# A fused cross-attention, self-attention and expert layer: how the averaged character rows get their transposed copy, and the order of three steps at the loop's entry

**Profiler page.** The page is one execution under the profiler, slowest core; times in us unless marked ns, Lnnn a source line. Parts: engine busy times, 40 slices in busy tenths (PEclk is TensorE's granted clock), DMA queues, the critical chain, the costliest instruction groups (busy, mean ns, idle before and its releaser), DMA issues.

```text
span 1212.2 us, 16043 instructions
## 1 busy us (share of the span) xinstructions
PE 1065.7 (88%) x6382; PEld 729.4 (60%) x6382; DVE 602.1 (50%) x894; ACT 388.4 (32%) x594; POOL 3.5 (0%) x20
## 2 busy tenths in 40 slices
PE   8989999999999999999999999999875666556656
PEld 8768878888888888888765747664422222222223
DVE  2368878878878878878753265221211111111111
ACT  1245546546546546556432163100100000000000
POOL 1000000000000000000000000000000000000000
PEclk9989999999999999999999999999999888899899
DMA  9157989978877787787739215999999999999996
GB/s 359 52 183 279 320 297 343 331 275 293 276 276 279 276 294 271 268 307 268 281 123 405 84 57 209 412 427 426 363 428 427 428 429 427 429 428 428 427 428 280
DMA packets 89823, 381.44 MB, mean 315 GB/s; under 512 B 5568, under 2 KB 5696, under 8 KB 72768
## 3 DMA queue, kind: packets, MB, share of 16 engines
q1 hardware_dynamic: 89792, 381.00, 81.0%
HBM read 355.29 MB, written 25.69 MB: 314 GB/s over the span
## 4 chain that ended last, share of the span: by engine, by line
PE 68%; DMA 27%; DVE 3%; ACT 1%; issue 1%; SPq 0%; DVEq 0%
DMA wd<-in_r_down 24%; PE ps L577 7%; PE ps L579 7%; PE ps L578 7%; PE ps L590 6%; PE ps L592 6%; PE ps L591 6%; PE ps L957 3%; PE ps L880 3%; PE ps L550 2%; PE ps L563 2%; PE ps L932 2%; PE ps L967 2%; PE ps L938 2%; PE ps L901 1%; PE ps L914 1%
## 5 line engine op out<-in xcount | busy, mean ns | idle before, releaser
L577 PE MATMUL ps<-ctt_hi,q_hi 128*128 128x512 f32 x392 | 155.9, 398 | 5.4 <-DVE ctt_lo L1240 5.4
L578 PE MATMUL ps<-ctt_lo,q_hi 128*128 128x512 f32 x392 | 155.5, 397 | 0.0
L579 PE MATMUL ps<-ctt_hi,q_lo 128*128 128x512 f32 x392 | 155.5, 397 | 0.0
L590 PE MATMUL ps<-nat_hi,pt_hi 128*128 128x512 f32 x368 | 145.6, 396 | 1.5 <-DVE pt_lo L1250 1.5
L592 PE MATMUL ps<-nat_hi,pt_lo 128*128 128x512 f32 x368 | 145.8, 396 | 0.0
L591 PE MATMUL ps<-nat_lo,pt_hi 128*128 128x512 f32 x368 | 144.7, 393 | 0.0
L1557 DVE TENSOR_TENSOR hh<-sg,ps 128x256 f32<-128x256 f32 x32 | 13.5, 422 | 248.9 <-PE ps L938 248.9
L957 PE MATMUL ps<-wd,hh_t 128*32 128x512 f32 x512 | 78.4, 739 | 63.7 <-DMA wd<-in_r_down 58.6
L1011 ACT ACTIVATE nat_hi<-nat 128x2048 fp32r<-128x2048 f32 x48 | 91.9, 1916 | 83.4 <-DMA nat<-in_ctx_rows 83.4
L1240 DVE TENSOR_TENSOR ctt_lo<-ctt,ctt_hi 128x2048 fp32r<-128x2048 f32 x49 | 111.1, 2290 | 14.3 <-ACT ctt_hi L1007 14.1
L1245 DVE TENSOR_TENSOR nat_lo<-nat,nat_hi 128x2048 fp32r<-128x2048 f32 x48 | 109.9, 2289 | 6.7 <-ACT nat_hi L1011 4.6
(11 more groups left out here) (273 smaller groups left out, 1284.0 us busy)
## 6 DMA issues: line engine op xcount, KB each, us to landing
wu<-in_r_up SPq DMA_DIRECT2D x32, 2048.0 KB, 41.7
wd<-in_r_down SPq DMA_DIRECT2D x32, 2048.0 KB, 40.4
wg<-in_r_gate SPq DMA_DIRECT2D x31, 2048.0 KB, 39.2
ctt<-in_ctx_t SPq DMA_DIRECT2D x49, 1024.0 KB, 7.9
nat<-in_ctx_rows SPq DMA_DIRECT2D x48, 1024.0 KB, 7.4
strips<-turned SPq DMA_DIRECT2D x96, 256.0 KB, 5.8
pt<-strips SPq DMA_DIRECT2D x24, 1024.0 KB, 4.8
w_gate<-in_w_g_t SPq DMA_DIRECT2D x2, 1024.0 KB, 12.2
```

Source lines behind the costliest of these rows:

```text
L577: mm(o, qh, ctt_hi[par][:, c, :], start=(c == 0), stop=False)
L578: mm(o, qh, ctt_lo[par][:, c, :], start=False, stop=False)
L579: last = mm(o, ql, ctt_hi[par][:, c, :], start=False, stop=(c == HC - 1))
L590: mm(o, p_hi[:, w, :], n_hi[:, t, :], start=(first and t == 0), stop=False)
```

**Timings so far.**

- Time, median of 3: 1214.19 us (1212.7 to 1215.1)
- The profiled execution, its own time: 1214.05 us
- Its span in the profile: 1212.2 us
- Busy: PE, DVE, ACT: 88%, 50%, 32% of the span
- Chain that ended last: PE 68%, DMA 27%, DVE 3%, ACT 1%
- TensorE waited for the low column parts (DVE): 5.4 us, once
- TensorE waited for the low probabilities (DVE): 1.5 us, once
- TensorE waited for expert weights (DMA), `wd` and `wu`: 58.6 us and 37.4 us

**Task.**

```python
def xattn(char_emb, subword_emb, ...):          # 256 rows, 25088 rows, width 512
    Q_char = _linear(char_emb, Wq_c, bq_c)
    K_sub, V_sub = _linear(subword_emb, Wk_s, bk_s), _linear(subword_emb, Wv_s, bv_s)
    char2sub = softmax(Q_char @ K_sub.T * scale) @ V_sub
    Q_sub = _linear(subword_emb, Wq_s, bq_s)
    K_char, V_char = _linear(char_emb, Wk_c, bk_c), _linear(char_emb, Wv_c, bv_c)
    sub2char = softmax(Q_sub @ K_char.T * scale) @ V_char
    sub2char = _interp_linear(sub2char, 256)    # each output row averages two rows of 25088
    gate = sigmoid(concat([char2sub, sub2char]) @ Wg.T + bg)
    return gate * char2sub + (1 - gate) * sub2char

x = x + xattn(layernorm(x), ctx_1024, ...)
x = x + attention(layernorm(x), ...)            # 16 heads
x = x + experts(layernorm(x), ...)              # shared expert + 32 routed experts, top 1
```

**Patch.** TensorE no longer makes the columns of `s2c` by a second product of 16 matmuls; it makes `s2c` first, and transposes it (8 transposes) after the scores of block 2. The first turn of TensorE's loop is written out for that. ACT copies `s2c` out of PSUM after it has split the columns of blocks 2 and 3, not before. DVE copies `s2c_t` out of PSUM inside its first pair, behind the low parts of those columns. The sync engine stores and reloads the first strips (`spread(0)`) ahead of its wait for the `s2c` product and of the load of row block 1.

```diff
@@ sync engine
             load_columns(3, 1)
+            spread(0)
             sp.wait_ge(s["s2c_in_psum"], 1)
             load_rows(1, nat[1], nat_loaded[1])
-            spread(0)
@@ TensorE
             pe.wait_ge(s["pavgt_ready"], 1)
-            out = by_chunk(4)
-            for o in range(HC):
-                for c in range(QT):
-                    last = mm(out[:, o, :], vc[:, c, o * P:(o + 1) * P], pavg_t[:, c, :], start=(c == 0), stop=(c == QT - 1))
-            last.then_inc(s["s2ct_in_psum"], 1)
             for t in range(QT):
                 for c in range(QT):
                     last = mm(ps[:, 6 + t, :], pavg_t[:, c, t * P:(t + 1) * P], vc[:, c, :], start=(c == 0), stop=(c == QT - 1))
             last.then_inc(s["s2c_in_psum"], 1)
 
+            scores(2, 0)
             pe.wait_ge(s["s2c_ready"], 1)
-            with pe.Fori(1, NS) as u:
+            transposes(s2c, by_chunk(4), s["s2ct_in_psum"])
+            scores(3, 1)
+            for half in range(2):
+                pair_product(0, half)
+            with pe.Fori(2, NS) as u:
                 for half in range(2):
                     scores(u * 2 + half, half)
                 for half in range(2):
@@ ACT
             def pair(u, par, first=False):
                 columns_hi(u * 2 + 1, 1, u * 16 + 16)
+                if first:
+                    act.wait_ge(s["s2c_in_psum"], 1)
+                    act.activation(s2c[:, :, :], bank(6, 2), ACT.Copy).then_inc(s["s2c_ready"], 1)
                 rows_hi(u - 1, 0)
                 probs_hi(u - 1, 0)
@@
             exps(0, 0)
-            act.wait_ge(s["s2c_in_psum"], 1)
-            act.activation(s2c[:, :, :], bank(6, 2), ACT.Copy).then_inc(s["s2c_ready"], 1)
             columns_hi(2, 0, 32)
             pair(1, 1, first=True)
@@ DVE
                 columns_lo(u * 2 + 1, 1)
                 if sums:
                     accumulate(u - 2, par)
+                else:
+                    dve.wait_ge(s["s2ct_in_psum"], 1)
+                    dve.tensor_copy(s2c_t[:, :, :], bank(4, 2).rearrange("p b (h n) -> p (b h) n", n=NQ)
+                                    ).then_inc(s["s2ct_ready"], 1)
                 rows_lo(u * 2 - 2, nat[0], nat_hi[0], nat_lo[0])
                 block_max(u * 2, 0)
                 probs_lo(u * 2 - 2, 0)
@@
             for half in range(2):
                 turn(half, half)
-            dve.wait_ge(s["s2ct_in_psum"], 1)
-            dve.tensor_copy(s2c_t[:, :, :], bank(4, 2).rearrange("p b (h n) -> p (b h) n", n=NQ)).then_inc(s["s2ct_ready"], 1)
-
             pair(1, 1, sums=False)
```

**Forecast.** The prediction took a latency chain at the loop's entry, not TensorE's work, as the bound. An earlier start of 4.2 us, less 1.0 for transposes and 0.3 for waiting, gave 2.9 us, or 1211.3 us, range 1208.4 to 1214.0.

**After the run.** New time over old: 0.9967, so close to no change.

| | before | after |
|---|---|---|
| Time, median of 15 | 1214.19 us (1208.6 to 1217.3) | 1210.22 us (1206.59 to 1213.64) |
| Ratio after to before, 95% interval | | 0.9967 (0.9956 to 0.9979) |
| The profiled execution, its own time | 1214.05 us | 1208.44 us |
| Its span | 1212.2 us | 1206.7 us |

The change makes the kernel faster: 4.0 us by the medians. The profiled execution of after is quick even for this kernel, so the two spans, 5.5 us apart, overstate the change.

A forecast was written before the change was run, and what follows sets the result against it.

The forecast's parts named there:

- The scores start earlier because ACT is free at 71.5 us: Loop entry: column splitting starts at about 71.5 instead of 75.7, so TensorE starts block 2's scores 4.2 us earlier.
- Block 2's scores at the slow clock: Loop entry: TensorE still idles about 4.7 us, so the slow start stays; block 2's scores took 8.2 us before.
- Eight transposes: On TensorE, between block 2's scores and the first products: they add about 1 us.
- DVE behind the transposes: DVE waits for transposes until about 85.1, finishes at about 91.0; TensorE waits some 0.3 us for the first products.
- The strips sent earlier: Sync engine at the entry: strips leave about 2 us earlier without a row load ahead, so they are no limit.
- The gain survives the loop and the expert loads: Behind the entry: the loop waited on TensorE only 1.5 us, expert loads follow its progress; 2.9 us reach the end.
- the probabilities were to be there in time: Next round: block 3's maximum is taken only about 2 us earlier, not 3, yet probabilities should come in time.
- The forecast's slower case: Loop: shifted DVE order makes probabilities late by 0.2 us in each of 23 rounds, about 1215.9 us; slower 0.07.
- The slow clock did not last through block 3's scores: Entry case: slow clock lasts through block 3's scores, costing 2.6 us more, almost no gain left (1213.9 us).
- The better case: Entry case: the shorter idle stretch no longer drops TensorE's clock, winning 2.6 us more (1208.7 us).
- the removed product: Loop entry: taking 16 matmuls out of the chain ahead of block 2's scores removes 3.6 us from it.

**Why the prediction was right, and which of its terms were mis-sized.**

The prediction said 1211.3 us, in a range of 1208.4 to 1214.0, and faster; the kernel took 1210.22 us against 1214.19 (ratio 0.9967, interval 0.9956 to 0.9979).

**The main cause.** At the loop's entry ACT stood idle 3.28 us for a small product (s2c), copied it (about 0.95 us) and only then split the columns that TensorE's next scores needed. Now ACT splits those columns first. Counted from the 14 small matmuls that keep TensorE warm just ahead of the s2c product, the scores start 4.46 us earlier (at 8.98 instead of 13.44 us) and the loop's first product 4.05 us earlier (23.11 instead of 27.16). The medians moved by 4.0 us. With the old 16 matmuls put back and only the order kept new, the scores still started at 8.98 us and the kernel took 1207.52 us (ratio to before 0.9952, 0.9934 to 0.9970); that interval overlaps the whole change's, but its first product came 2.85 us sooner in the trace. So the order alone is enough for the gain; in the new order the matmuls taken out lay where TensorE would have been idle. With only ACT's old order put back (the s2c copy ahead of the columns) and the product still gone, the scores started 3.55 us earlier than before, the first product 2.04 us earlier, and the kernel took 1211.02 us (ratio 0.9981, 0.9964 to 0.9999). Each of the two parts shortens the same wait of ACT, and they do not add.

**The chain, term by term.**

- The scores start earlier because ACT is free at 71.5 us: forecast 4.2 us. By the times in the two traces it is 80.14 - 75.94 = 4.20; counted from the same 14 small matmuls it is 4.46, since ACT came free 0.14 us sooner after them and the way from the split to the scores took 0.12 us less.
- Block 2's scores at the slow clock: the prediction kept the 8.2 us of before, although the idle stretch ahead of them shrank. They took 7.22 us (before 8.11). This is the term that was mis-sized most: the 0.89 us between the two was put at nothing, and it is most of the difference between the 2.9 us forecast and 4.05 us. The rows show three stretches of before and three of after: the stretch and its length in us, the busy time of PE, its weight loads, DVE, ACT and POOL, the granted clock, the DMA share and GB/s. First before:

```profile
74.75:78.50 3.75, 0.00 (x0) 0.00 (x0) 0.90 (x1) 3.75 (x3) 0.00 (x0) 1.00 0.65 156
78.75:85.25 6.50, 5.11 (x12) 4.06 (x13) 5.55 (x3) 2.42 (x2) 0.00 (x0) 0.50 0.70 234
85.50:88.00 2.50, 2.50 (x12) 2.01 (x11) 0.00 (x0) 0.00 (x0) 0.00 (x0) 1.00 0.87 367
```

Then after:

```profile
71.50:76.25 4.75, 0.32 (x2) 0.30 (x2) 4.09 (x4) 4.75 (x7) 0.00 (x0) 1.00 0.52 103
76.50:79.50 3.00, 3.00 (x8) 2.32 (x8) 1.54 (x1) 1.53 (x1) 0.00 (x0) 0.50 0.64 171
79.75:84.00 4.25, 4.25 (x25) 3.51 (x23) 0.00 (x0) 0.07 (x1) 0.00 (x0) 1.00 0.83 290
```

A granted clock of 0.50 is 1.2 GHz and 1.00 is 2.4 GHz. Before, TensorE stood idle from 74.71 us; the clock fell at about 78.6, 1.5 us ahead of the scores, and was back at about 85.5, 5.3 us into them. After, TensorE stood idle from 71.51 us and started again at 75.94; only then, at about 76.3, did the clock fall, and it was back at about 79.7. So both scores ran in part at the lower level, after for a shorter time. With 72 small matmuls put into the idle stretch the clock did not fall, the scores took 5.68 us and the kernel 1207.53 us: the idleness brings the fall. In the Trainium skill, TensorE: Matmul & The Clock Gate, section "What's actually happening", these are the clock's two levels, and the number of slow matmuls differs between runs of one kernel. The traces agree on the levels (a slow 128x512 matmul starts 0.427 us after the last, a fast one 0.233 us). On the number, the traces go with the idle stretch: with 5.43 us and, in the kernel with ACT's old order, 5.34 us of idleness the scores took 8.11 and 8.32 us; with 4.43 us and, in the kernel with the strips sent late again, 4.42 us they took 7.22 and 7.23. No kernel was traced twice, so it is not shown that the idle stretch alone decides, nor how much of the 0.89 us other executions have.
- Eight transposes: forecast 1.0 us, measured 83.95 - 83.16 = 0.79 us.
- DVE behind the transposes: forecast a wait of TensorE of 0.3 us. It shows as 0.28 us of idleness, 0.44 us with the restart of the matmuls (90.07 against 89.63, where a gapless start would have been).
- The strips sent earlier were no limit: right. With the sync engine's old order put back the first product started at 23.12 us instead of 23.11.
- The gain survives the loop and the expert loads, which follow TensorE's progress: right. In the changed kernel and four variants of it (the old product put back, ACT's old order put back, the strips sent late again, TensorE kept busy in its idle stretch) the first product moved by 2.0 to 6.9 us and the medians by 3.1 to 6.6 (by the ratios 2.3 to 6.1), in nearly the same order. A small miss is in the round right behind the entry: the probabilities were to be there in time, but DVE began their low part at 111.32 us and the products started at 112.69, about 0.25 us later than without a gap.

So the sum reads 4.46 + 0.89 (block 2's scores) - 0.79 (transposes) - 0.44 (wait) - 0.07 (block 3's scores) = 4.05 us.

**The ways in which it could have ended otherwise.** The forecast's slower case, probabilities late in every round by 0.2 us, did not come: after, TensorE waited for them 0.3 us at the entry, and only two of the 22 later rounds started their products late, by about 0.25 us each (at 112.69 and 246.88); before it waited 1.5 us. The slow clock did not last through block 3's scores (5.68 us, before 5.61). The better case, in which the shorter idle stretch no longer drops the clock, came in part: 0.89 us of its 2.6. Before, the 1.5 us were one wait in one round, at 162.70 us. The kernel with the old matmuls kept had one such wait too, of 1.7 us, in another round; so the place is not fixed. Before, a late transfer brought it. The chain of before has this round and the one ahead of it (start us, us, what):

```profile
123.89 0.57 SPq L341
124.50 6.19 DMA strips<-turned
...
146.31 1.90 SPq L341
148.25 7.10 DMA strips<-turned
```

In the later one the last start of the stores on the sync engine took 1.3 us longer and the stores 0.9 us longer; what delayed them was not followed up.

**What the forecast did not see.** It took the removed product for a part of what shortens the chain. The same reordering without the transposes is 2.85 us earlier at the first product than the whole change: 1.54 us of clock that does not fall, 0.79 us of transposes, 0.44 us of waiting for DVE behind them and 0.08 us of a slower restart.

**What stays open.** The profiled executions are 5.5 us apart, more than the entry explains. At the end of the loop they are 7.1 us apart (its last scores are followed by the gate product at 605.16 us before and at 598.08 after): 3.8 us are the entry (4.05 less the later start-up), 1.2 us is the shorter wait for late probabilities within the loop, and about 2 us are spread over the rounds, in which the 48 product matmuls of after mostly took 11.1 us and those of before 11.2. The four variants have such shorter groups too: in three of them they begin behind a wait of TensorE (1.7, 0.8 and 0.3 us), in the one kept busy without one, and before had its wait of 1.5 us and kept 11.2. What sets it was not settled. About 1 us of this lead was lost again in the self-attention (6.8 us at its first matmul of scores, 5.8 at the last), where the granted clock was 0.87 from 692 to 700 us after and 1.00 in the same work before. The medians, 4.0 us apart, can do with the entry alone; whether other executions have the shorter groups, no trace shows.

**What to carry to other kernels.**

When an engine works through a fixed order, look first for what it waits for ahead of the work that releases the bottleneck engine, and move the non-urgent wait and copy behind it. Price work taken off an engine by where it lies: 3.6 us of matmuls in a stretch that becomes idle anyway are worth nothing, and may be worth less than nothing, since they kept TensorE's clock up here (scores of 5.68 us with them, 7.22 without). After reordering, look at how long TensorE still stands idle ahead of its next burst; here filling that stretch was worth another 1.5 us at the first product.

**What the runs showed of the hardware that was not expected.**

- Behind an idle stretch of TensorE of 4.4 us block 2's scores took 7.2 us (two traces), behind one of 5.3 to 5.4 us 8.1 and 8.3 us, and behind 0.98 and 0.41 us 5.68 us. The changed kernel, with 0.9 us less idleness than the one with ACT's old order, reached the first product 2.0 us earlier. These are one trace each of six kernels.
- The clock can fall after the engine is at work again: in the changed kernel TensorE had started at 75.94 us and the clock fell at about 76.3. In the kernel with the strips late it had started at 76.25 and the clock fell at about 76.7. Both still paid 1.5 us.
- The 48 product matmuls of a round took 11.2 us in some rounds and 11.1 in others of the same execution, at a granted clock of 1.00; the 48 score matmuls took 11.2 in both.
